# Attention: the maxima of a step's second image are subtracted in the next step

## The edit

The function that multiplies keys by queries and subtracts the maxima is cut in two. The subtraction of the first image of a step keeps its place. That of the second image is issued in the next step, behind its first logits by query and ahead of the weighing; ScalarE takes the exponential of that image at the start of the next step as well.

```diff
                             pe.matmul(bank[:, half * T:half * T + T], k[:, head, keys], q[:, head, queries],
                                       start=half == 0, stop=False, skip_group_check=True)
+
+                def subtract_maxima(g):
+                    both = unit[:TH, :].rearrange("p (a t) -> p a t", a=1).to_broadcast([TH, 2, TH])
                     pe.wait_ge(max_ready, g + 1)
                     for head in range(2):
...
                 for n in range(STEPS + LAG):
                     if n < STEPS:
                         logits_by_query(2 * n)
+                    if 1 <= n <= STEPS:
+                        subtract_maxima(2 * n - 1)
                     if n >= LAG:
                         weigh_values(n - LAG)
                     if n in rel_first:
...
                     if n < STEPS:
                         logits_by_query(2 * n + 1)
                         logits_by_key(2 * n)
+                        subtract_maxima(2 * n)
                         logits_by_key(2 * n + 1)
                     if n in rel_second:
                         rel(rel_second[n])
...
                 for n in range(STEPS + LAG):
+                    if 1 <= n <= STEPS:
+                        exponentials(2 * n - 1)
                     if n >= LAG:
                         keep_even(n - LAG)
                     if n in rel_first:
                         rel(rel_first[n])
                     if n < STEPS:
                         exponentials(2 * n)
-                        exponentials(2 * n + 1)
                     if n in rel_second:
                         rel(rel_second[n])
```

More of the change, by code:

```diff
@@ L1123, in logits_by_key @@
                     queries = slice(b * T, (b + 1) * T)
-                    both = unit[:TH, :].rearrange("p (a t) -> p a t", a=1).to_broadcast([TH, 2, TH])
                     for head in range(2):
```

## The program it belongs to

```python
bias = (rel_h[..., :, None] + rel_w[..., None, :]).reshape(b, NH, h * w, h * w)
attn = jnp.einsum('bnqd,bnkd->bnqk', q, k) * scale + bias
attn = jax.nn.softmax(attn, axis=-1)
out = jnp.einsum('bnqk,bnkd->bnqd', attn, v)
```

## Baseline

| what | before |
|---|---|
| median of 3 runs | 1681.78 us |
| the profiled execution's own time | 1685.86 us |
| its span | 1683.3 us |
| PE busy | 1421.0 us (84%) |
| DVE busy | 1113.0 us (66%) |
| ACT busy | 775.8 us (46%) |
| maxima, DVE L1326, 192 of them | 186.8 us, mean 973 ns |
| exponentials, ACT L1280, 192 of them | 158.4 us, mean 826 ns |
| idle time of DVE just before the maxima | 135.3 us, of it 133.3 us until PE L1115 |
| mean granted clock of TensorE | 0.795 of full speed |

### Its profile

One profiled execution on the slowest core, in us unless ns is written; L12 is line 12 of the kernel. 1 busy time (PEld: TensorE's weight loads), 2 busy tenths in 40 slices (PEclk: granted clock), 3 DMA queues, 4 the chain that ended last, 5 costly groups with the idle time before them and its releaser, 6 DMA issues. The chain is left out here.

```text
span 1683.3 us, 49539 instructions
## 1 busy us (share of the span) xinstructions
PE 1421.0 (84%) x19315; PEld 1207.3 (72%) x19315; DVE 1113.0 (66%) x3772; ACT 775.8 (46%) x1702; POOL 429.0 (25%) x686
## 2 busy tenths in 40 slices
PE   4958888888887588999977889989997779999978
PEld 4847777777776577777755657778886468777756
DVE  7868787787888755766657693644444664667654
ACT  3733333333335555555523432645555265556542
POOL 2722222222225400000032210456664121000005
PEclk9955555555556789999976579999998579999998
DMA  3000000000001256887715302432233556797922
GB/s 93 1 21 4 4 4 4 4 4 4 4 4 31 89 163 148 271 241 169 144 44 168 128 15 103 138 106 86 87 90 94 165 156 146 211 250 196 200 58 58
DMA packets 71586, 164.46 MB, mean 98 GB/s; under 512 B 17698, under 2 KB 42730, under 8 KB 68860
## 3 DMA queue, kind: packets, MB, share of 16 engines
q1 hardware_dynamic: 65980, 148.44, 33.0%
q0 software_dynamic: 5376, 12.85, 2.6%
HBM read 93.84 MB, written 67.42 MB: 96 GB/s over the span
## 5 line engine op out<-in xcount | busy, mean ns | idle before, releaser
L1326 DVE TENSOR_REDUCE l_mt<-l_ps 98x4 fp32r<-98x784 f32 x192 | 186.8, 973 | 135.3 <-PE l_ps L1115 133.3
L514 PE MATMUL gru_ps_r<-gru_hp,gru_wp 128*128 128x16 f16 x3920 | 200.2, 176 | 67.9 <-DVE gru_hp L489 67.9
L514 PEld LDWEIGHTS gru_ps_r<-gru_hp,gru_wp 128*128 128x128 f16 x3920 | 150.9, 106 | 88.3 <-DVE gru_hp L489 88.3
L1280 ACT ACTIVATE l_arena<-l_ps 98x784 f32<-98x784 f32 x192 | 158.4, 826 | 89.9 <-PE l_ps L1136 75.6
L514 PE MATMUL gru_ps_n<-gru_hp,gru_wp 128*128 128x16 f16 x3920 | 191.2, 174 | 0.0
L580 ACT ACTIVATE gru_reset<-gru_ps_r,gru_unscale 128x32 f32<-128x32 f32 x196 | 56.3, 287 | 216.6 <-PE gru_ps_r L514 216.6
L514 PEld LDWEIGHTS gru_ps_n<-gru_hp,gru_wp 128*128 128x128 f16 x3920 | 150.0, 104 | 0.0
L567 POOL TENSOR_TENSOR gru_kept<-gru_keep,l0s_state 128x32 f32<-128x32 f32 x196 | 49.3, 251 | 305.5 <-ACT gru_keep L582 305.5
L1115 PE MATMUL l_ps<-l_arena,l_arena 128*98 128x196 f32 x768 | 107.3, 262 | 17.1 <-DVE l_mt L1326 14.4
L1115 PEld LDWEIGHTS l_ps<-l_arena,l_arena 128*98 128x98 f32 x768 | 88.6, 167 | 40.4 <-DVE l_mt L1326 34.8
L1136 PE MATMUL l_ps<-l_unit,l_mt 98*98 98x196 f32 x768 | 110.8, 267 | 0.0
(11 more groups left out here) (378 smaller groups left out, 4051.7 us busy)
## 6 DMA issues: line engine op xcount, KB each, us to landing
l_arena<-qk SPq DMA_DIRECT2D x96, 294.0 KB
qk<-l_arena SPq DMA_DIRECT2D x48, 392.0 KB, 6.0
rel<-l_arena SPq DMA_DIRECT2D x24, 686.0 KB
l_arena<-rel SPq DMA_DIRECT2D x48, 343.0 KB
qk<-l_arena SPq DMA_DIRECT2D x12, 784.0 KB, 6.5
l_arena<-in_experts_dram SPq DMA_DIRECT2D x8, 1152.0 KB, 8.0
l_arena<-x SPq DMA_DIRECT2D x24, 294.0 KB, 6.4
l_arena<-x SPq DMA_DIRECT2D x24, 196.0 KB, 2.9
```

The costliest lines, as they stand in the source:

```text
L514: last = pe.matmul(out[:, b, B * m:B * m + B], wp[:, wi, g, m, :], hp[:, b, part, B * k:B * k + B], start=False, stop=True, skip_group_che ...
L1280: act.activation(probs[g % SLOTS][:TH, :, :], banks, ACT.Exp).then_inc(p_ready, 1)
L1326: dve.tensor_reduce(mt[:TH, g % 2, :], ps[:TH, S_BANK:S_BANK + 2, :TB].rearrange("p c (h k) -> p c h k", h=2), AXIS.X, ALU.max, negate=Tru ...
```

## Forecast, written ahead of the run

Steps without relative positions were taken as bound by a TensorE-VectorE ring holding a 0.36 us subtraction. Taking it out saves 2 x 26 x 0.26 = 13.5 us, 1681.8 - 13.5 = 1668.3 us, range 1659 to 1676.

## On the chip

The kernel needs nearly the same time, 0.48% less.

| what | before | after |
|---|---|---|
| median, 20 runs each | 1683.77 us | 1673.4 us |
| ratio after / before | | 0.9952, 95% interval 0.9938 to 0.9966 |
| span of the profiled execution | 1683.3 us | 1676.0 us |
| idle time of DVE just before the maxima | 135.3 us | 109.8 us |
| 47 steps of the first attention | 201.8 us | 197.1 us |

A step is timed from the first weight load of its first logits by query to that of the next step; the last step has no next one, so 47 are counted. The ratio is 8.1 us of the time before, and its interval 5.7 to 10.4 us; the two medians lie 10.4 us apart, at the end of it, and the two attentions of the traces gave 9.1 us.

The account below looks back on a forecast made before the run.

Parts of the forecast that it names:

- the ring: Steps without relative positions: TensorE and VectorE wait on each other over the same banks; subtraction holds 0.36 us of 3.72 us.
- The length of the step: Steps without relative positions: 1.78 + 1.68 = 3.46 us, 0.26 us less than before.
- The term of 1.78: TensorE's half of a step without relative positions: logits 0.55, subtraction 0.36 and weighing 0.87, 1.78 us against 1.68 for maxima.
- That 52 steps gain alike: Both layers, 26 steps without relative positions in each: every one gains 0.26 us, 13.5 us in all.
- The likeliest time and the chances: Whole kernel: likeliest 1668 us; chances 0.78 faster by over 0.5%, 0.15 within 0.5%, 0.07 slower.
- Steps with relative positions: TensorE nearly full, about 0.2 us between last logits by key and subtraction; next logits await the same maxima; no gain counted.
- ScalarE has room for the exponential in either place: ScalarE in the attention steps: the exponential fits in its old or new place; no size given.
- The way to a slower end: 44 steps with relative positions: weighing and relative products 0.36 us later, other steps gain nothing; 15.8 us more, 1697.6 us.

## Review

### Why the prediction named the right cause and gave too large a sum

The main cause of the measured gain is the one forecast. In steps without relative positions logits by query, maxima and the next logits by query form a ring through one pair of PSUM banks, and the subtraction of the second image's maxima stood inside it. Out of the ring, the step fell from 3.72 to 3.39 or 3.45 us, 12.6 us in 42 steps of both attentions. With TensorE's part of the change alone these steps were as short, so the gain in them is TensorE's order and not ScalarE's.

- **The length of the step.** Forecast 3.46 us, as 1.78 us of TensorE's work in one half and 1.68 us of waiting for the maxima in the other. Measured 1.71 or 1.72 and 1.67 to 1.74 us, in the mean 0.30 us less a step in place of 0.26. TensorE sets the first half, as forecast: the subtraction starts 0.36 us behind the logits, the weighing 0.56 us behind the subtraction and the next logits 0.80 us behind the weighing, which is also the pace where products of relative positions follow it. The term of 1.78 was too large by 0.06 us, since the weighing was put in with its recorded length, 0.87 us, and not from one start to the next.
- **That 52 steps gain alike.** This is the step that failed: 13.5 us were forecast, and the ratio of 0.9952 is 8.1 us. It was assumed that nothing but the ring can stand in these steps. The two at place 11 behind the relative positions gained nothing in each layer (3.73 us), as VectorE's last subtraction for the relative positions, 0.96 us, holds back their maxima, and four steps lost 5.3 us to a wait that was not looked for: VectorE's reciprocal of the softmax sums of eight images waits for sums that go to memory and back through full queues. Before the change that wait was 0.19 us in one layer and none in the other, so there was no slack to spare; with shorter steps it became 2.56 and 2.46 us. The wait cost TensorE 1.90 us, and then about 2.8 us at a granted clock of 0.50. With the reciprocals issued one step later the steps concerned fell from 10.1 to 6.85 us in both layers and the ratio to 0.9921 (0.9901 to 0.9941); with the eight reloads of the layer's input moved later instead, to 0.9897 (0.987 to 0.9925). The kernel before with the reciprocals later stayed at 0.9994 (0.9971 to 1.0017). The intervals of 0.9952 and 0.9921 overlap at their edges; it is the traces that show what went, 3.2 us a layer, not the totals alone.
- **The likeliest time and the chances.** The median of 1673.4 us lies between the likeliest time of 1668 and the upper end of the range, 1676. Most of the chance, 0.78, had gone to faster by over 0.5%; the ratio says 0.48%, with an interval of 0.34 to 0.62%, so the runs don't decide on which side of that edge it lies. That the time is as near as it is owes something to luck: the larger gain of each step and 1.8 us from steps in which nothing was counted made up for part of the 6.3 us by which the four steps behind the late sums fell short of the forecast.
- **VectorE's order.** The Trainium skill, page "PSUM — Partial Sum Buffer", section "Engine vs sequencer instructions", says that VectorE's queue is strictly first in, first out. The trace agrees: the maxima start 0.27 us after the reciprocal's start and not one of them ahead of it, though their logits were there.
- **Steps with relative positions.** Nothing was forecast for them. Those with one product changed by 0.5 us of 148.2. Those with two gave 1.4 us; 2.0 us came from the step at place 1 of the first group, 7.07 and 6.97 us before and 6.01 and 6.00 after, where the stretch at half clock was missing, and part of it was lost elsewhere. That step had the half clock again, at 6.75 us, in the kernel with the later reciprocals, whose code up to there is that of the changed kernel. In the two kernels with the old order all four layers have the half clock there, in the three with the whole change two of six. So about 0.3 us a layer of this gain stays in any case, and 0.75 us comes and goes with the clock.
- **ScalarE has room for the exponential in either place.** Wrong as it was put. With TensorE's part of the change alone and ScalarE's order as before the ratio was 1.0 (0.9978 to 1.0022), though the steps without relative positions were as short as in the changed kernel. ScalarE's busy time has room, but its order doesn't: an exponential that waits for a later subtraction holds up the copy of the relative positions, behind which VectorE frees their bank, about 0.65 us a step at three places of each group, and more where TensorE's clock falls; the steps with relative positions took 225.9 us in both layers in place of 215.7. The moved exponential is what keeps the gain.
- **The way to a slower end** was a subtraction that pushes weighing and relative products back by 0.36 us in 44 steps. In the traces these steps took 217.5 us before and 215.7 after. The push shows once in each layer, at place 0 of the second group (5.34 us against 4.96 and 5.00), and place 3 of each group gives 0.3 us back. It does not add up, since the subtraction left the end of the same step.

What stays open is how much of the differences between 8.1 us (ratio), 9.1 us (attentions in the traces) and 10.4 us (medians) is the rest of the program; they lie within what single executions differ by.

### What to carry to other kernels

When a ring of waits is made shorter, list everything that comes round at a fixed time rather than at a fixed number of steps, transfers to memory and back above all, and look at how long each consumer had waited before: 0.19 us of wait in the old trace means that there is no slack, and it is not small in the new one. Put an instruction that waits for a transfer as late in its engine's order as its own consumer allows, so that work in the ring doesn't queue behind it, and look at what it then stands ahead of: one step later it cost 0.2 us at place 11. When a producer moves to another step, move its consumer on every engine as well, since an engine with half its time free still blocks by order.

### What the runs showed of the hardware

A store of the sums, 12 KB in two transfers, took 8.9 us from its last issue until the load that waits for it could be issued, in a stretch with a DMA share of 1.04; at the end of the layer, with a share of 0.08, the same pair took 1.33 us. The Trainium skill, page "DMA: Bandwidth & Descriptors", section "Latency and other measured facts", puts the access to HBM at 0.2 us on average and 2 us under high load. The times here also hold issue and transfer; the quiet pair lies between the two figures, the busy one is more than four times the larger, and the measurement decides. Taking the input's loads out of the stretch shortened it to 7.3 us, so time behind other transfers is part of it. The DMA share was 1.03 there, so a full share alone doesn't tell how long such a store takes.

After TensorE's idle time of 1.90 us the granted clock was 0.50, the level of 1.2 GHz, over the next 2.8 us, and 0.91 in the 3.6 us behind them. An idle time of 1.72 us in the kernel before was followed by the same, and one of 1.35 us in the changed kernel by no loss of clock; in the windows of the kernel before the fall is the second line:

```profile
1429.30:1431.60 2.30, 0.60 (x7) 0.42 (x4) 1.59 (x2) 0.68 (x2) 0.00 (x0) 0.99 0.91 169
1431.60:1434.70 3.10, 3.08 (x18) 3.09 (x19) 0.99 (x2) 0.54 (x1) 0.00 (x0) 0.50 0.61 132
```

The same place of the changed kernel keeps the clock:

```profile
1426.20:1428.50 2.30, 0.98 (x11) 0.80 (x8) 1.59 (x2) 1.37 (x2) 0.00 (x0) 1.00 0.93 169
1428.50:1431.50 3.00, 2.39 (x22) 2.21 (x22) 1.59 (x2) 1.37 (x2) 0.00 (x0) 1.00 0.67 142
```

The kernel with the later reciprocals ran the same code up to this place with the same wait, 1.34 us, and had 0.50 over the 3.0 us behind it, and the kernel with the reloads later kept the full clock; so whether a wait of this size is followed by the half clock differed from one execution to the next. The Trainium skill, page "TensorE: Matmul & The Clock Gate", section "What's actually happening", says that the gate passes either half or all of the pulses, 1.2 or 2.4 GHz and nothing between. The trace agrees where a window lies inside one state, 0.50 and 1.00 here.
